# Low halves of the second layer's queries by a TensorE product and ScalarE's cast, with unscaled tokens, ScalarE masks and reordered queries

## The chip, the cores and the metric

The kernel runs on the 8 cores of one Trainium2 chip, one batch element on each core, with no traffic between them. The metric is the device time in microseconds (us) of the slowest core. Cores 0 to 3 are one die, cores 4 to 7 the other.

## The reference

For one batch element (56 tokens x of 128 features, a context of 1500 rows):

```
x = x + tanh(g0) * attention0(layernorm(x), ctx)      # 16 heads of 8, biases, output projection
x = x + tanh(g1) * experts(layernorm(x))              # 8 experts, top 2, only the one of highest index counts
x = x + tanh(g2) * attention1(layernorm(x), ctx)      # layernorm with gain and bias, 16 heads of 64 over one
                                                      # shared key/value head, plus silu(gate) * h @ Wff2
x = x + tanh(g3) * ternary(layernorm(x))              # 8-bit tokens, ternary weights, 3-tap convolution, silu,
                                                      # 8-bit hidden values, ternary weights
```

## The kernel before

Everything is written by hand: the order of the instructions on each engine is the order of the code in the blocks `block.sync`, `gpsimd`, `vector`, `scalar` and `tensor`, and engines wait for each other by semaphores (`E[...]`, and one set per attention, `A0` and `A1`). `done(ins, key)` raises a semaphore, `link(ins)` makes the next VectorE instruction wait for this one, `begun` does not. No scheduler moves anything.

**Start.** SyncE's queue loads the tokens `xs`, three blocks of the transposed context `xT` and `wqN`; ScalarE's queue loads `cols` (identity and biases), `wkT` and `bq0`. TensorE runs eleven idle products (`keep_clock`), then `tokens(0)` transposes the normalised tokens `z`, `keep_clock(WARM_BIAS)` adds one idle product, and then come the query product (`wqN`), the bias product of the split queries (`bq0`), and the key products `keys0(0)`, `keys0(1)`, `keys0(2)`. ScalarE casts each key block to bf16 (`khi`), VectorE takes the rest (`klo`). Queries are split alike (`qs`). Then VectorE takes the row maxima of score blocks (`block_of_maxima`, `mxc<-mxb`), from a ring of two PSUM banks (`mxb`).

**Attention.** For each of 4 head groups and 3 thirds of the context: scores in PSUM (`sc`), exponentials by ScalarE (`P`), products with the values (`acc`). `steps(L)` sets the interleaving. Each group first needs its maxima: `max_row` (TensorE), a copy by ScalarE into the queries (`max_in_q`), then `scores`.

**Experts.** VectorE finds the expert of each token: `disp4` (one column per expert of a half), `dw4` (weights), `routed`. GpSimd multiplies the identity mask `join` with `disp4` into `own4`. TensorE computes the first expert layer (`up(0)` to `up(3)`), the transposed dispatch (`disp_tr`), and `own4_spread`. ScalarE scales the hidden rows (`hact`), VectorE adds them (`h01`, `h23`), TensorE transposes and gathers (`hidden`), VectorE applies relu and masks (`hT`), and the second layer (`down`) follows.

**Second attention's queries.** After the layernorm `tokens(2)` transposes `z`; ScalarE applies gain and bias into `zT`; `queries1(g)` projects the queries of group g into PSUM bank g (`sc`), ScalarE casts them to bf16 (`QS1`), VectorE subtracts this from the bank and keeps the rest (`QB1`, function `low_queries`). Between them TensorE runs score products for the maxima (`max_scores`, `mxb<-KS,QS`), key transpositions and the feed-forward products (`feed`). `keys_values` scales the context's keys and values on VectorE.

**End.** The tokens are quantised to 8 bits (`xq`), TensorE meanwhile runs 14 idle products (`WARM_QUANTISED`). Convolution products (`lin1`) follow, tanh by ScalarE, then VectorE scales and rounds by adding a large constant (`hs`, `ROUND`), subtracts it again with a cast to bf16 (`q2`), TensorE transposes, ScalarE copies (`hqT`), and the last product is `lin2`.

Of the kernel before, what the change touches and what calls it, by code (L numbers as in the profile page):

```python
# [15 lines left out]
HG = H // G  # L16
# [28 lines left out]
WARM_START, WARM_BIAS, WARM_SCALE, WARM_QUERIES, WARM_QUANTISED, WARM_HIDDEN = 11, 1, 4, 1, 14, 10  # L45
# [23 lines left out]
def build(nc, t, out):  # L69
    ctx = ExitStack()  # L70
    with ctx:
# [3 lines left out]
        def sem(name):  # L75
# [75 lines left out]
        x0b, x1b, ln1 = sb("x0b", [BOTH, 128]), sb("x1b", [BOTH, 128]), sb("ln1", [BOTH, 13])  # L151
        zT1 = sb("zT1", [128, BOTH])
# [18 lines left out]
        q2, hqT = sb("q2", [128, FH], bf16), sb("hqT", [128, FC // 2, 128], bf16)  # L171
# [15 lines left out]
            q1_proj q1_hi q1_lo ff_proj ff_tanh ff_ready out1 out1_side xq_ready xq_tr xqT_ready lin1 conv_tanh hq_ready hq_tr  # L187
# [75 lines left out]
        FILLS = ("halves", "ones", "KS0_pad", "MB", "VS0", "KS0", "x0b", "b2", "onesb", "KS1_pad", "KB1_pad", "KB1", "xqT")  # L263
# [61 lines left out]
        def _(pool):  # L325
# [54 lines left out]
            put("xqT", xqT[:], 0.0)  # L380
            nc.gpsimd.tensor_scalar(bvb[:], ones[:, 0:HALF], bv, None, ALU.mult).then_inc(E["wo0_ready"], 1)
# [25 lines left out]
            def low_keys1(c):  # L407
# [6 lines left out]
            pool.wait_ge(E["disp_ready"], 1)  # L414
            nc.gpsimd.tensor_tensor(own4[:], join[0:BOTH, None, :].broadcast_to([BOTH, EH, HALF]),  # L415
                                    disp4[:, :, None].broadcast_to([BOTH, EH, HALF]), ALU.mult).then_inc(E["own4_ready"], 1)
            finished(E["own4_ready"])
# [59 lines left out]
        def _(v):  # L477
# [17 lines left out]
            def layernorm(k, factor, guard, meanwhile=lambda: None):  # L495
# [5 lines left out]
                done(nc.vector.tensor_scalar(w_, var, factor, guard, ALU.mult, ALU.add), "var_ready")  # L501
                link(nc.vector.tensor_scalar(minus, var, -0.5 * factor, -0.5 * guard, ALU.mult, ALU.add))
# [5 lines left out]
                return nc.vector.tensor_scalar(z[:, k, :], xs[:, k, :], mean, r1, ALU.subtract, ALU.mult)  # L508
# [71 lines left out]
            done(layernorm(0, 1.0, EPS), "z_ready")  # L580
            v.wait_ge(cols_in, 16)
# [115 lines left out]

            v.wait_ge(E["up"], 2)
            v.wait_ge(E["hact_ready"], 1)
            done(nc.vector.scalar_tensor_tensor(h01[0:BOTH], bank[1][0:BOTH, :], dw4[:, 1:2], hact[:, 0, :], ALU.mult, ALU.add), "h01_ready")  # L700
            keys_values(1, 2)
# [25 lines left out]
            keys_values(8, NT)  # L727
# [6 lines left out]
            def low_queries(g):  # L734
                v.wait_ge(E["q1_hi"], g + 1)
                done(nc.vector.tensor_tensor(QB1[0:64, g, :], bank[g][0:64, 0:GQ], QS1[0:64, g, :], ALU.subtract), "q1_lo")

            for i in range(6):
                block_of_maxima(A1, 1, i)
# [639 lines left out]
```

## Time and profile before

| what | value |
|---|---|
| median of 3 runs | 110.93 us (109.39 to 115.87) |
| the profiled execution: its own time | 109.13 us |
| its span (slowest cores 0, 1, 4, 5) | 107.3 us; the other cores 106.8 to 107.1 |
| granted TensorE clock | 0.996 to 1.000 on every core |
| TensorE busy | 98.1 us of the span |
| VectorE, ScalarE, GpSimd busy | 73.7, 45.6, 47.4 us |

The profile is one execution, read on core 5. PE is TensorE, PEld its weight loads, DVE VectorE, ACT ScalarE, POOL GpSimd. The span lies 1.83 us below the execution's own time. An fp32 product shows as two PE instructions, a bf16 product or a transposition as one. Durations of neighbouring instructions overlap, so the distance between two starts is often shorter than the duration of the first.

### The profile page before, as it was taken

The numbers are of one execution on the slowest core, as the hardware profiler recorded it, in microseconds if no ns is written. First come the engines' busy times: TensorE is split into PE (matmuls) and PEld (weight loads), VectorE is DVE, ScalarE is ACT, GpSimd is POOL, SyncE is SP. The second block draws the span as 40 slices with busy tenths as digits, with TensorE's granted clock in tenths as the row PEclk, the third lists the DMA queues.
The fourth block names the chain that finished last, engine by engine and source line by source line (L and its number), as shares of the span: only waits on it lengthen the run. The fifth ranks groups of instructions, "written<-read, shape, count | busy, mean of one in ns | idle before, by whom it ended". The sixth has DMA issues, their size and how long they took to land.

```text
span 107.3 us, 2634 instructions; the slowest of 8 cores (106.8 to 107.3 us)
## 1 busy us (share of the span) xinstructions
PE 98.1 (91%) x1029; PEld 64.4 (60%) x1031; DVE 73.7 (69%) x206; ACT 45.6 (43%) x91; POOL 47.4 (44%) x69
## 2 busy tenths in 40 slices
PE   5989999999988999899978999999999999999951
PEld 2345774676757787259936667477477576863520
DVE  1516979969796647879693898987967739265261
ACT  1307669383839200351654538247056273100110
POOL 5698810005840852201327936079769490931000
PEclk9999999999999999999999999999999999999998
DMA  3890368963799999999992000000000000000000
GB/s 59 171 241 30 72 146 240 237 141 78 215 328 291 296 281 234 358 400 177 189 151 48 0 0 0 6 0 0 0 0 6 3 0 0 6 0 0 0 0 11
DMA packets 10183, 11.84 MB, mean 110 GB/s; under 512 B 874, under 2 KB 7090, under 8 KB 10171
## 3 DMA queue, kind: packets, MB, share of 16 engines
q1 hardware_dynamic: 9875, 11.52, 42.2%
q10 hardware_dynamic: 296, 0.15, 0.7%
q8 instruction: 8, 0.13, 0.6%
q14 instruction: 4, 0.03, 0.1%
HBM read 10.49 MB, written 0.03 MB: 98 GB/s over the span
## 4 chain that ended last, share of the span: by engine, by line
PE 70%; DVE 15%; ACT 5%; DMA 4%; issue 3%; SPq 1%; POOL 1%; DVEq 0%; ACTq 0%; POOLq 0%
PE sc L945 28%; PE acc L945 16%; PE mxb L945 13%; PE misc L945 10%; DVE mxc L514 7%; DMA wqN<-in_wqN 4%; ACT P L817 2%; PE misc L1065 2%; SPq L269 1%; DVE klo L591 1%; DVE wqs L718 1%; ACT khi L830 1%; DVE w L540 1%; POOL own L415 1%; DVE hs L775 0%
## 5 line engine op out<-in xcount | busy, mean ns | idle before, releaser
L514 DVE TENSOR_REDUCE mxc<-mxb 112x1 f32<-112x500 f32 x48 | 31.4, 675 | 7.9 <-PE mxb L945 7.1
L817 ACT ACTIVATE P<-sc 125x896 f32<-125x896 f32 x24 | 21.2, 916 | 3.4 <-PE sc L945 2.8
L945 PE MATMUL sc<-QS,KS 128*128 128x224 bf16 x96 | 16.6, 260 | 0.7 <-ACT P L817 0.5
L945 PE MATMUL sc<-idle 128*128 128x512 bf16 x39 | 10.8, 422 | 1.4 <-DVE idle L578 1.2
L945 PE MATMUL acc<-P,KV 125*64 125x224 f32 x96 | 11.7, 365 | 0.0
L945 PEld LDWEIGHTS sc<-QS,KS 128*128 128x128 bf16 x96 | 8.9, 98 | 4.3 <-ACT P L817 1.0
L945 PE MATMUL sc<-QB,KB 96*128 96x224 bf16 x48 | 10.1, 260 | 0.0
L945 PE MATMUL mxb<-khi,QN 128*112 128x500 bf16 x24 | 9.2, 400 | 0.4 <-DVE mxc L514 0.2
L540 DVE TENSOR_TENSOR w<-P 125x448 f32<-125x448 f32 x12 | 7.8, 654 | 2.3 <-ACT P L817 2.3
L945 PE MATMUL mxb<-KS,QS 128*112 128x500 bf16 x24 | 9.0, 396 | 0.0
L945 PEld LDWEIGHTS sc<-idle 128*128 128x128 bf16 x41 | 4.1, 108 | 6.7 <-issue 2.7
L945 PEld LDWEIGHTS acc<-P,KV 125*64 125x64 f32 x96 | 5.8, 136 | 3.0 <-ACT P L817 1.0
L386 POOL TENSOR_SCALAR wo<-woR,cols 128x128 f32<-128x128 f32 x4 | 2.4, 605 | 11.7 <-DMA rows<-in_rows 11.4
L945 PE MATMUL acc<-P,VS 125*32 125x168 f32 (+1 forms) x192 | 7.0, 264 | 0.0
L945 PEld LDWEIGHTS acc<-P,VS 125*32 125x32 f32 x192 | 5.2, 109 | 1.9 <-ACT P L817 1.0
L453 POOL TENSOR_TENSOR quarter<-w 125x448 f32<-125x448 f32 x3 | 3.6, 1215 | 5.5 <-DVE w L540 5.5
L410 POOL TENSOR_TENSOR split<-KV,split 125x256 bf16<-125x256 f32 x3 | 2.0, 671 | 8.2 <-ACT split L872 8.2
L805 ACT CAST QB<-misc 32x224 bf16<-32x224 f32 x4 | 1.3, 337 | 9.7 <-PE misc L945 9.7
L945 PEld LDWEIGHTS sc<-QB,KB 96*128 96x128 bf16 x48 | 4.7, 98 | 0.3
L801 ACT COPY A<-acc 128x224 f32<-128x224 f32 x8 | 2.8, 346 | 4.8 <-PE acc L945 4.7
L945 PEld LDWEIGHTS mxb<-khi,QN 128*112 128x112 bf16 x24 | 3.0, 127 | 3.0 <-DVE mxc L514 1.4
L445 POOL TENSOR_TENSOR taps<-bw,convw 128x512 f32<-128x512 f32 x3 | 4.1, 1360 | 0.2
(254 smaller groups left out, 181.7 us busy)
## 6 DMA issues: line engine op xcount, KB each, us to landing
w<-in_L_ffn_w SPq DMA_DIRECT2D x2, 1024.0 KB
wo<-in_L_xattn_Wo SPq DMA_DIRECT2D x2, 512.0 KB, 13.0
convw<-in_convw SPq DMA_DIRECT2D x1, 768.0 KB, 9.9
xT<-in_ctxT SPq DMA_DIRECT2D x3, 250.0 KB, 5.3
KS<-khi SPq DMA_DIRECT2D x8, 93.8 KB, 3.1
ctxN<-in_ctx SPq DMA_DIRECT2D x1, 672.0 KB
wq<-in_L_xattn_Wq SPq DMA_DIRECT2D x1, 512.0 KB, 5.5
wff<-in_L_xattn_Wff SPq DMA_DIRECT2D x1, 512.0 KB, 6.3
```

Of the source, the lines that this page charges most:

```text
L269: sp.dma_start(dst, src).then_inc(s, 16)
L386: nc.gpsimd.tensor_scalar(wo0[:, j, :], woR[:, G - 1, :], qmask[:, j:j + 1], None, ALU.mult).then_inc(E["wo0_ready"], 1)
L410: nc.gpsimd.tensor_tensor(split[:, ts, DK1:2 * DK1], KV[:, ts, 0:DK1], split[:, ts, 0:DK1], ALU.subtract)\
L445: nc.gpsimd.tensor_tensor(taps[:, k, :], bw1[:], convw[:, k, :], ALU.mult).then_inc(E["tern1"], 1)
L453: nc.gpsimd.tensor_tensor(quarter[:], half[:, 0], half[:, 1], ALU.add).then_inc(quarter_sums, 1)
L514: nc.vector.tensor_reduce(mxc[:, L, g, m, c:c + 1], mxb[i % MAX_RING][0:MQ, 0:CH], AX.X, ALU.max)\
L540: nc.vector.tensor_tensor(pairs[:, g % 2, u], p[:, 0:2], p[:, 2:4], ALU.add).then_inc(paired, 1)
L801: nc.scalar.copy(A[:, g % 2, :], acc[:, 0:GQ]).then_inc(A_["evac"], 1)
L805: nc.scalar.copy(dst[:, g, :], misc[spare:spare + 32, 0:GQ]).then_inc(A_["max_in_q"], 1)
L817: nc.scalar.activation(P[:, n % P_RING].rearrange("p (a k) n -> p a (k n)", a=2), sc[n % SC_RING][0:KT, :, 0:2 * GQ], ACT.Exp, scale=scale ...
L945: return nc.tensor.matmul(dst, lhsT, rhs, start=start, stop=stop, skip_group_check=True, tile_position=pos)
L1065: last = nc.tensor.transpose(inverse_bank(L, g)[:, at:at + BOTH], rec[:, L, g, k:k + 1].broadcast_to([BOTH, 128]), ident[0:BOTH, 0:BOTH])
```

## The change

Five edits, on four engines.

1. **Unscaled tokens.** `layernorm` no longer writes the scaled tokens. It writes `z` as tokens minus mean as soon as the variance is known, and at the end a 56x56 diagonal `diag` (identity times 1/std). `tokens(k)` is a product of `z` with `diag` in place of a transposition. For the second attention the gain and bias are applied by VectorE (between two parts of `keys_values`) in place of ScalarE.
2. **Start.** The idle product `WARM_BIAS` is gone. `keys0(0)` stands ahead of the query product, the bias product `bq0` behind `keys0(2)`.
3. **ScalarE masks.** `own4` is made by four ScalarE instructions (one per column) in place of one of GpSimd; two stand ahead of the first `hact`, two behind it. `disp_tr` no longer waits for `own4`. On VectorE `keys_values(1, 2)` stands ahead of `h01`.
4. **Second attention's queries.** `queries1` of groups 0 and 1 is cut in two halves with maxima products between, and the first half of group 0's queries has a cast of its own. VectorE's `low_queries` is gone: a TensorE product `less_high(g)` adds minus the bf16 queries to the bank (`nidentb` is minus the identity) and ScalarE casts the sum into `QB1`.
5. **End.** `q2` is gone: TensorE transposes the rounded fp32 `hs`, and ScalarE subtracts the constant while it copies (`less_round` as bias). The order of small VectorE steps before `xq` changes: the wait for `rstd0` comes earlier.

```diff
 layernorm:
                 done(nc.vector.tensor_scalar(w_, var, factor, guard, ALU.mult, ALU.add), "var_ready")
+                nc.vector.tensor_scalar(z[:, k, :], xs[:, k, :], mean, None, ALU.subtract)
...
-                return nc.vector.tensor_scalar(z[:, k, :], xs[:, k, :], mean, r1, ALU.subtract, ALU.mult)
+                return nc.vector.tensor_scalar(diag[:, k // 2, :], ident[0:S, 0:S], r1, None, ALU.mult)
 vector, layer 2:
-            keys_values(8, NT)
+            keys_values(8, 9)
+            v.wait_ge(E["zT_tr"], 3)
+            done(nc.vector.tensor_scalar(zT[:, 2, :], misc[:, 0:S], lng[:, 0:1], lng[:, 1:2], ALU.mult, ALU.add), "zT_ready")
+            keys_values(9, NT)
...
-            def low_queries(g):
-                v.wait_ge(E["q1_hi"], g + 1)
-                done(nc.vector.tensor_tensor(QB1[0:64, g, :], bank[g][0:64, 0:GQ], QS1[0:64, g, :], ALU.subtract), "q1_lo")
...
-            link(nc.vector.tensor_scalar(hs[:], hs[:], sc2, ROUND, ALU.mult, ALU.add))
-            done(nc.vector.tensor_scalar(q2[:], hs[:], ROUND, None, ALU.subtract), "hq_ready")
+            done(nc.vector.tensor_scalar(hs[:], hs[:], sc2, ROUND, ALU.mult, ALU.add), "hq_ready")
 scalar:
+            def own_masks(first, end):
+                for e in range(first, end):
+                    done(nc.scalar.activation(own4[:, e, :], join[0:BOTH], ACT.Identity, scale=disp4[:, e:e + 1]), "own4_ready")
+            own_masks(0, 2)
             a.wait_ge(E["dw_ready"], 1)
             scaled_hidden(0)
+            own_masks(2, EH)
             scaled_hidden(1)
...
+            def low_queries(g):
+                a.wait_ge(E["q1_less"], g + 1)
+                done(nc.scalar.copy(QB1[0:64, g, :], bank[g][0:64, 0:GQ]), "q1_lo")
 tensor:
-                done(nc.tensor.transpose(dst, z[:, k, :], ident[0:S, 0:S]), "zT_tr")
+                done(mm(dst, z[:, k, :], diag[:, k // 2, :]), "zT_tr")
...
+            def less_high(g):
+                pe.wait_ge(E["q1_hi"], g + 2)
+                done(mm(bank[g][0:64, 0:GQ], nidentb[0:64, 0:64], QS1[0:64, g, :], start=False, pos=(0, 0)), "q1_less")
...
-                last = nc.tensor.transpose(bank[2].bitcast(bf16)[:, c * 128:c * 128 + 128], q2[:, c * 128:c * 128 + 128], identb[:])
+                last = nc.tensor.transpose(bank[2][:, c * 128:c * 128 + 128], hs[:, c * 128:c * 128 + 128], ident)
```

Three places show how instructions move. First TensorE at the start of the program, before the change (`cols` holds the identity, `sc` the PSUM banks of the keys, `wqN` and `wq` query weights, `bq` the queries' bias, `mxb` the maxima's banks):

```order
L945 MATMUL sc<-idle 128x512 x11
L955 MATMUL misc<-cols,z 128x56
L945 MATMUL sc<-idle 128x512
L945 MATMUL sc<-zT,wqN 128x56
L945 MATMUL acc<-bq 96x224
L945 MATMUL sc<-xT,wkT 128x500 x2
L945 MATMUL mxb<-khi,QN 112x500
L945 MATMUL sc<-xT,wkT 128x500
L945 MATMUL acc<-zT,wq 96x56 x4
```

One idle product, the query product and the bias product stand between the tokens and the first key product. The same place after the change:

```order
L960 MATMUL sc<-idle 128x512 x11
L960 MATMUL misc<-diag,z 128x56
L960 MATMUL sc<-xT,wkT 128x500
L960 MATMUL sc<-zT,wqN 128x56
L960 MATMUL sc<-xT,wkT 128x500
L960 MATMUL mxb<-khi,QN 112x500
L960 MATMUL sc<-xT,wkT 128x500
L960 MATMUL acc<-bq 96x224
L960 MATMUL acc<-zT,wq 96x56 x4
```

The first key product now follows the tokens at once, the query product comes second, and the bias product has moved behind the last key product. Second, ScalarE in the experts, before the change (`L,rt` the gate's exponentials, `hact` the scaled hidden rows, `moec` holds the transposed dispatch, `own4b` the spread masks):

```order
L881 ACTIVATE L,rt<-L,rt 120x8
L886 ACTIVATE hact<-sc,dw 120x512 x2
L892 COPY moec<-misc 32x64
L894 COPY own4b<-sc 128x256
L872 CAST split<-KV 125x4x64 x2
```

There ScalarE has only the two scalings between the gate and the dispatch's copy. After the change (`own` is `own4`):

```order
L874 ACTIVATE L,rt<-L,rt 120x8
L885 ACTIVATE own<-moec,disp 120x64 x2
L879 ACTIVATE hact<-sc,dw 120x512
L885 ACTIVATE own<-moec,disp 120x64 x2
L879 ACTIVATE hact<-sc,dw 120x512
L894 COPY moec<-misc 32x64
L896 COPY own4b<-sc 128x256
```

Two masks now stand ahead of each scaling. Third, TensorE from the second attention's queries to its seventh maxima product, before the change (`sc0`, `sc1` hold the queries' banks, `split` the keys to be transposed, `wff1` the feed-forward weights):

```order
L945 MATMUL sc0<-zT,wq1 64x56 x16
L945 MATMUL mxb0<-KS1,QS1 112x500
L945 MATMUL mxb1<-KS1,QS1 112x500
L1224 MATMUL misc<-identb,split 128x125 x4
L945 MATMUL sc1<-zT,wq1 64x56 x8
L945 MATMUL mxb0<-KS1,QS1 112x500
L945 MATMUL sc1<-zT,wq1 64x56 x8
L945 MATMUL mxb1<-KS1,QS1 112x500
L945 MATMUL acc<-zT,wff1 64x56 x4
...
L945 MATMUL mxb1<-KS1,QS1 112x500
L945 MATMUL acc<-zT,wff1 64x56 x8
L945 MATMUL mxb0<-KS1,QS1 112x500
```

Two maxima products wait behind all queries of groups 0 and 1. After the change:

```order
L960 MATMUL sc0<-zT,wq1 64x56 x8
L960 MATMUL mxb0<-KS1,QS1 112x500
L960 MATMUL sc0<-zT,wq1 64x56 x4
L960 MATMUL mxb1<-KS1,QS1 112x500
L960 MATMUL sc0<-zT,wq1 64x56 x4
L1238 MATMUL misc<-identb,split 128x125 x4
L960 MATMUL sc1<-zT,wq1 64x56 x8
L960 MATMUL mxb0<-KS1,QS1 112x500
L960 MATMUL sc0<-QS1,nidentb 64x224 x2
...
L960 MATMUL sc1<-QS1,nidentb 64x224 x2
L960 MATMUL mxb1<-KS1,QS1 112x500
L960 MATMUL acc<-zT,wff1 64x56 x8
```

The first maxima product now stands behind half the queries, and four products with `nidentb` have come in, two behind the third maxima product and two ahead of the sixth.

## Rows read from the trace of the kernel before

**Rows 1.** The page's part 1: busy us, share, instructions by engine.

```profile
PE 98.1 (91%) x1029; PEld 64.4 (60%) x1031; DVE 73.7 (69%) x206; ACT 45.6 (43%) x91; POOL 47.4 (44%) x69
```

**Rows 2.** All engines by time, core 5: start, us, engine, line, tiles, shapes, count.

```profile
5.97 0.27 PE L955 MATMUL misc<-cols,z 56*128 56x56 f32 x1
...
6.60 0.40 PE L945 MATMUL sc<-zT,wqN 128*128 128x56 f32 x2
...
6.93 0.61 PE L945 MATMUL acc<-bq 4*96 4x224 f32 x2
...
7.47 1.94 PE L945 MATMUL sc<-xT,wkT 128*128 128x500 f32 x4
...
9.26 0.30 ACT L843 ACTIVATE qn<-sc,cols 128x56 bf16<-128x56 f32 x1
...
9.67 1.00 PE L945 MATMUL sc<-xT,wkT 128*128 128x500 f32 x2
...
10.51 0.81 PE L945 MATMUL acc<-zT,wq 128*96 128x56 f32 x8
...
10.71 0.68 ACT L830 ACTIVATE khi<-sc,cols 128x500 bf16<-128x500 f32 x1 [0.57 <-PE sc L945]
...
11.35 0.34 ACT L847 CAST qs<-acc 96x224 bf16<-96x224 f32 x1
...
12.61 0.68 DVE L514 TENSOR_REDUCE mxc<-mxb 112x1 f32<-112x500 f32 x1
```

**Rows 3.** DMA issues, core 5: count, KB, us from issue's start to landing.

```profile
wkT<-in_wkT ACTq DMA_DIRECT2D x1, 64.0 KB, 5.1
```

**Rows 4.** ScalarE's queue by time, core 5: the issue of `wkT`.

```profile
1.16 0.44 ACTq L834 DMA_DIRECT2D wkT<-in_wkT  x1
```

**Rows 5.** All engines by time, core 5, in the experts' stage.

```profile
44.66 0.22 DVE L689 TENSOR_SCALAR disp<-moec,rt 120x4 f32<-120x4 f32 x1
...
44.99 0.68 DVE L693 TENSOR_SCALAR dw<-disp,rt 120x4 f32<-120x4 f32 x1
45.03 0.61 POOL L415 TENSOR_TENSOR own<-moec,disp 120x256 bf16<-120x256 f32 x1 [3.21 <-DVE disp L689]
...
45.70 1.27 ACT L886 ACTIVATE hact<-sc,dw 120x512 f32<-120x512 f32 x2 [1.65 <-DVE dw L693]
...
47.42 0.87 DVE L706 SCALAR_TENSOR_TENSOR h<-sc,dw,hact 120x256 f32<-120x256 f32 x2
```

**Rows 6.** Chain that ended last, core 5, second attention's queries: start, us, what.

```profile
56.67 1.15 PE sc L945 x32
...
57.87 0.60 PE mxb L945 x2
...
59.31 0.35 PE mxb L945
...
63.03 0.29 PE misc L945 x2
...
64.69 0.21 PE mxb L945
...
65.96 0.78 PE sc L945 x8
```

**Rows 7.** VectorE by time, core 5: low halves of the queries; quantised tokens.

```profile
62.88 0.67 DVE L736 TENSOR_TENSOR QB<-sc,QS 64x224 bf16<-64x224 f32 x2
...
97.98 0.28 DVE L771 TENSOR_SCALAR xq<-z,fs 56x128 f32<-56x128 f32 x1
```

**Rows 8.** Chain that ended last, core 5, the kernel's end.

```profile
95.04 3.71 PE sc L945 x18
...
103.35 0.30 DVE q L783
...
103.70 0.30 PE sc L1316 x2
104.03 0.38 ACT hqT L937
```

More of the change, by code:

```diff
@@ L579, in _ @@
             v.wait_ge(x_in, 16)
-            done(layernorm(0, 1.0, EPS), "z_ready")
-            v.wait_ge(cols_in, 16)
+            done(layernorm(0, 1.0, EPS, lambda: v.wait_ge(cols_in, 16)), "z_ready")
             v.wait_ge(E["qn_proj"], 1)
@@ L695, in _ @@
             done(nc.vector.tensor_tensor(mine, mine, tgates[0:BOTH, 2:3], ALU.mult), "mine_ready")
+            keys_values(1, 2)
             v.wait_ge(E["up"], 2)
@@ L821, in _, with tokens @@
             mine = rt[:, 5:6]
-            def tokens(k, src, gain=False):
+            def tokens(k, src):
                 a.wait_ge(E["zT_tr"], k + 1)
-                done(nc.scalar.activation(zT[:, k, :], src, ACT.Identity, bias=lng[:, 1:2], scale=lng[:, 0:1]) if gain else
-                     nc.scalar.copy(zT[:, k, :], src), "zT_ready")
+                done(nc.scalar.copy(zT[:, k, :], src), "zT_ready")
             def high_keys(c):
@@ L936, in _ @@
             a.wait_ge(E["hq_tr"], 1)
-            done(nc.scalar.copy(hqT[:].rearrange("p c n -> p (c n)"), bank[2].bitcast(bf16)[:, 0:FC // 2 * 128]), "hqT_ready")
+            a.wait_ge(fill, filled["less_round"])
+            done(nc.scalar.activation(hqT[:].rearrange("p c n -> p (c n)"), bank[2][:, 0:FC // 2 * 128], ACT.Identity, bias=less_round[:]),
+                 "hqT_ready")
         @block.tensor
@@ L1238, in _, with queries1 @@
             pe.wait_ge(E["zT_ready"], 3)
-            def queries1(g):
-                for j in range(HG):
+            def queries1(g, heads=range(HG)):
+                for j in heads:
                     for lo in (0, HALF):
-                        last = mm(bank[g][lo:lo + DK1, j * S:j * S + S], wq1[:, g * HG + j, :], zT[:, 2, :], pos=(0, lo))
+                        last = mm(bank[g][lo:lo + DK1, j * S:j * S + S], wq1[:, g * HG + j, :], zT[:, 2, :], start=(j == 0), stop=False,
+                                  pos=(0, lo))
                 done(last, "q1_proj")
+            def less_high(g):
+                pe.wait_ge(E["q1_hi"], g + 2)
+                done(mm(bank[g][0:64, 0:GQ], nidentb[0:64, 0:64], QS1[0:64, g, :], start=False, pos=(0, 0)), "q1_less")
             def feed(c):
@@ L1268, in _ @@
             feed(1)
+            less_high(2)
+            less_high(3)
             max_scores(A1, 1, 5)
```

74 lines of the change are left out of this document (40 added, 34 removed).

## The prediction

> **What bounds the kernel now.** I read the busy shares first, then the chain of waits of the slowest cores, then the instructions by time at the five places that the edits touch. TensorE is busy for 98.1 of 107.3 us and VectorE for 73.7 [rows 1], so the first question at each place is whether TensorE's own work ends last, and the second is what it waits for where it doesn't. The answers differ by place. At the start the chain runs over the key products to the third cast (`khi`, 10.71), VectorE's remainders, and the maxima that begin at 12.61 [rows 2]. In the experts it runs over the masks of GpSimd at 45.03 and the scaled hidden rows [rows 5]. From 56.67 to 63.03, in the second attention's queries, it is TensorE alone, without one VectorE piece [rows 6]. At the end it is a ladder of short steps on three engines [rows 8].
>
> **Start.** The token product takes two instructions, like the query product (0.40), where the transposition took 0.27 [rows 2]. It starts at 5.97 as before, since the eleven idle products ahead of it stay, and ends at about 6.4. The first key product can follow at once if its weights are there: `wkT` is issued at 1.16 and lands 5.1 later, at 6.26 [rows 3, 4]. Before, an idle, a query and a bias product stood there and it began at 7.47. One key product takes 1.94 / 2 = 0.97, the query product 0.33 (6.60 to 6.93), and the maxima product between the second and third key product 0.26 (7.47 + 1.94 = 9.41 to 9.67) [rows 2]. So the third begins at 6.40 + 0.97 + 0.33 + 0.97 + 0.26 = 8.93 in place of 9.67: 0.74 earlier. The bias product (6.93 to 7.47: 0.54) now lies behind it, so the split queries' products begin at 8.93 + 0.84 + 0.54 = 10.31 and not at 10.51: only 0.2 earlier. The maxima need both: by the keys they come 0.74 earlier, by the query cast (11.35, ends 11.69) 0.2 plus whatever of the 0.92 from there to 12.61 was waiting for VectorE's third key remainder [rows 2]. Since the key cast ends at 11.39 and a remainder of 500 columns follows, most of the 0.92 was waiting. I take **-0.65**, with ends 0 and -0.8. What follows (the stacked key transfers are issued after the casts and move with them) keeps its distance. The earlier unscaled `z` and the shorter last step gain nothing here: the idle products cover them.
>
> **Experts.** The wait of `disp_tr` for GpSimd's `own4` goes, and the next wait is for ScalarE, which must now make four masks around the two scalings. The nearest row to a mask is the 56-column activation with one per-partition operand, 0.30 [rows 2]; started back to back I count 0.27 each. Two masks from 44.93 (behind `disp`, 44.66 + 0.22) end at 45.48; the first scaling (1.27 / 2 = 0.64) ends at 46.1, two more masks at 46.65, the second scaling at 47.28, against 45.70 + 1.27 = 46.97 before [rows 5]. VectorE began `h23` only at 47.42, since a `keys_values` step stood ahead of it; that step now lies earlier. So `h23` begins at about 47.33: **-0.1**. The ends are -0.4 (masks at half the price) and +0.3 (`dw` no earlier, masks at 0.36).
>
> One row decides part of this. `dw` took 0.68 while GpSimd's mask instruction ran from 45.03 to 45.64, and `disp`, of the same shape, took 0.22 [rows 5]. The Trainium skill, "SBUF — State Buffer", section "SBUF: two separate sides", says that VectorE and GpSimd share a pair of ports under an exclusive lock held for a whole instruction, so that the other one blocks; the trace agrees, with 0.68 against 0.22. By that rule `dw` is ready 0.46 earlier without GpSimd and the term is -0.1; if `dw` stayed at 0.68, the first scaling would begin at 45.70 again and the term would be about +0.1.
>
> **Layernorm to queries.** One VectorE step of 56x128 (0.28, by the like one of [rows 7]) is put ahead, the last step shrinks to 56 columns, the product is 0.13 longer than the transposition [rows 2], and VectorE in place of ScalarE applies gain and bias. I take +0.1, ends 0 and +0.4 (0.28 + 0.13, nothing given back).
>
> **Queries.** Here TensorE gets more work and is the bound. Four products of 224 columns: eight such take 0.78 [rows 6], so 0.39. A maxima product takes 0.35 between fp32 products, 0.21 between bf16 products, and the first two in a row took 0.60 [rows 6]; now they stand apart, 0.70, while the third and the sixth get a bf16 neighbour, about -0.1 together. The first waits for a cast of half the queries and the key transposition for keys made later by VectorE: 0.05 each. Sum: 0.39 + 0.10 - 0.10 + 0.10 = +0.5. What is saved, VectorE's two pairs of subtractions of 0.67 each, begins at 62.88 [rows 7], when the last maxima are taken and `max_row` (63.03) is about to start; it hides behind TensorE. The casts that replace it are ScalarE's, which then waits for `max_row`. So with the layernorm **+0.6** at the first scores, ends +0.1 (the earlier first maxima pay) and +1.1 (ScalarE late, below).
>
> **End.** Quantising the tokens hides: `xq` is done at 97.98 + 0.28 = 98.26, but TensorE's idle products last until 95.04 + 3.71 = 98.75 [rows 7, 8], so the reordered small steps are worth nothing. The second rounding is on the path: from `q2` at 103.35 to the transpositions at 103.70 are 0.35 that go. Against it, two fp32 transpositions of 128 columns in place of bf16 ones (0.30), +0.1 (bounds 0 and 0.30, the price again), and a copy with a bias operand, +0.05 on 0.38 [rows 8]. **-0.2**, ends -0.35 and 0.
>
> **Sum.** -0.65 - 0.1 + 0.6 - 0.2 = -0.35: 109.13 - 0.35 = 108.8 us for an execution like the profiled one. That execution lies 1.8 below the median of the runs shown (110.93), and the forecast on the median's scale is 110.6. The ends add up to -1.45 and +1.4.
>
> **Rivals.**
> - *VectorE was the bound after all* and its relief counts: 4 subtractions, 1.34, come off, the added products hide. Then queries and layernorm are -1.3 and the sum is -0.65 - 0.1 - 1.3 - 0.2 = -2.25: 106.9, or 108.7 on the median's scale. For it: VectorE has a maximum to take before every `max_row`. Against it: no VectorE piece between 56.67 and 63.03 in the chain. 0.09.
> - *The reorder pays for its products*: the first maxima begin some 0.45 earlier and the query term is 0. Sum -0.95, 108.2 (110.0). 0.15.
> - *ScalarE becomes the bound in the queries*. It gets four casts more and one cut in two: five times 0.30 to 0.34 [rows 2], 1.6 in all, each in strict order between key copies. If half lands on the path, +0.8: sum +0.45, 109.6 (111.4). 0.17.
> - *TensorE loses its clock at the start*, the case on the other side. The idle product behind the tokens is gone and the first key product now waits for `wkT`, which has only 0.14 of slack (6.26 against 6.40). If on some core it lands so late that TensorE drops to 1.2 GHz, the key and query products of [rows 2], 3 x 0.97 + 0.33 + 0.54 + 0.64 = 4.4, take twice as long: no gain of 0.65 and up to 4.4 lost, about half of it on the path; sum +0.3 + 2.2 = +2.5, 111.6 (113.4). It decides only where TensorE stands idle there for longer than at its other waits, which left the granted clock at 1.000 (0.996 on core 5). The Trainium skill, "TensorE: Matmul & The Clock Gate", Part 1, says that the low level is the default and that idleness brings it back; no row here shows a fall in mid-kernel. 0.06.
>
> **How the numbers follow.** The forecast (sum within half a microsecond of -0.35) has 0.51; 0.02 is left for the unforeseen. A measurement of this kernel can tell about 2%, 2.2 us, from no change. Forecast, paying reorder and ScalarE lie within it; the relief of VectorE reaches its edge (108.7), the lost clock is beyond it. So faster 0.09, within 2% 0.83, slower 0.08. The range is 108.3 to 112.2: upwards the ends' +1.4 on the median, downwards the ends' -1.45 (109.5) and most of the 1.5 by which the lowest of the runs shown (109.39) lies below their median.
>
> **What would show it.** Right: first key product near 6.4, maxima from about 11.9; `dw` near 0.2; `own4_spread` waiting for ScalarE; `max_row` some 0.6 later relative to the end of `down`; no rounding step ahead of the last transpositions. Wrong: `max_row` earlier relative to `down`; TensorE waiting for ScalarE's casts between feed products; key products of 0.8 per pass; the second attention shorter between `max_row` and its last product, which I hold at the same length.

## The result and the profile after

The kernel after takes 115.57 us (median of 4 runs, 114.89 to 116.08); the kernel before, run beside it, takes 110.78 us (109.39 to 115.87). The ratio is 1.05, its 95% interval 1.0426 to 1.0575: 5% slower, where 110.6 and a fall of 0.3 us were forecast, and above the top of the range, 112.2. Medians here are over all executions, ratios over those that were neither slower on one die nor over 1.5% above the fastest of their kernel, and counts of core executions leave out only four (two of the kernel before, one each of "old layernorm" and "split alone") in which all four cores of one die were granted less than 0.96.

The loss shows first in the line of the granted clock. The page of the profiled execution (core 4, span 113.1 us, own time 114.89), parts 1 and 2:

```profile
PE 104.6 (92%) x1034; PEld 67.9 (60%) x1036; DVE 72.5 (64%) x204; ACT 47.6 (42%) x99; POOL 46.9 (41%) x69
...
PEclk9999999999999999999955555999999999999997
```

TensorE counts 6.5 us more busy time than in [rows 1] for five more instructions. Five slices of the clock, from some 57 us on, stand at half. Spans and granted clock by core, same execution:

```profile
core 0: 107.8 us, clock 1.000
...
core 4: 113.1 us, clock 0.933
```

Cores 1, 2, 4 and 7 lost the clock and four kept it; in the other executions they were other cores, 18 of 32 in all. So one execution shows the kernel with and without the loss. The same stretches on core 4 (columns: window, its length, busy us of TensorE, its weight loads, VectorE, ScalarE, GpSimd with counts, granted clock, DMA share, GB/s):

```profile
54.00:57.00 3.00, 1.79 (x22) 1.19 (x21) 2.55 (x12) 0.74 (x3) 0.32 (x1) 1.00 0.71 116
57.00:70.50 13.50, 13.47 (x107) 8.26 (x108) 5.64 (x10) 4.76 (x15) 5.92 (x5) 0.50 0.00 1
...
72.00:80.00 8.00, 8.00 (x67) 5.21 (x66) 6.47 (x12) 4.42 (x7) 3.44 (x4) 1.00 0.01 2
```

and on core 0:

```profile
57.00:70.50 13.50, 13.30 (x148) 8.41 (x148) 9.66 (x18) 7.46 (x18) 7.02 (x8) 1.00 0.24 39
```

In the same 13.5 us core 4 runs 107 TensorE instructions and core 0 runs 148, both busy nearly all the time: core 4 at 1.2 GHz, core 0 at 2.4. On core 2 the low clock ended some 3 us earlier. Between 54 and 57 us TensorE was busy for 1.79 of 3 us (1.77 on core 0, which kept its clock). Its waits there, core 4 by time (the last bracket is idle time and what ended it):

```profile
54.33 0.38 PE L960 MATMUL sc<-wqs,ones 128*128 128x2 f32 x2 [0.26 <-DVE wqs L716]
...
56.03 0.68 PE L960 MATMUL sc<-zT,wq 128*64 128x56 f32 x16 [0.52 <-DVE zT L727]
57.03 0.67 PE L960 MATMUL mxb<-KS,QS 128*112 128x500 bf16 x1 [0.32 <-ACT QS L917]
```

Before, the 0.58 ahead of the queries was the one larger wait there on nearly every core; core 5 of the kernel before:

```profile
56.67 1.15 PE L945 MATMUL sc<-zT,wq 128*64 128x56 f32 x32 [0.58 <-ACT zT L825]
```

Now there are three, the last behind only half the queries; the maxima product that ends it already takes 0.67, where core 0 takes 0.42.

Core 0 shows what the edits do without the loss. Times of the same work, core 5 of before against core 0 of after:

| point in the program | before | after, core 0 | gained (−) or lost since the point above | forecast | after, core 4 |
|---|---|---|---|---|---|
| maxima behind the start (`mxc`) | 12.61 | 11.68 | −0.93 | −0.65 | 11.69 |
| first product of `down` | 49.00 | 48.00 | −0.07 | −0.1 | 48.02 |
| first queries, second attention | 56.67 | 56.01 | +0.34 | +0.1 | 56.03 |
| `max_row` | 63.03 | 63.75 | +1.38 | +0.5 | 68.14 |
| output product of that attention | 91.74 | 92.38 | −0.08 | 0 | 97.69 |
| last VectorE step | 105.04 | 105.61 | −0.07 | −0.2 | 110.92 |

So a core that keeps its clock loses 0.57 where −0.35 was forecast, and a core that loses it for 13.6 us another 5.3. The pair of cores matters in two rows: core by core the maxima come 0.25 to 0.96 earlier, 0.57 in the median, and from the queries to `max_row` core 6 of the kernel after loses 1.13, not 1.38.

The start, core 0 by time, answers to [rows 2]:

```profile
5.72 0.42 PE L960 MATMUL misc<-diag,z 56*128 56x56 f32 x2
...
6.08 1.10 PE L960 MATMUL sc<-xT,wkT 128*128 128x500 f32 x2
...
11.68 1.86 DVE L513 TENSOR_REDUCE mxc<-mxb 112x1 f32<-112x500 f32 x3
```

The order works: the first key product is at 6.08 in place of 7.47. On three cores it waits for `wkT`, for 0.21, 0.74 and, on core 5, 0.73:

```profile
6.96 1.10 PE L960 MATMUL sc<-xT,wkT 128*128 128x500 f32 x2 [0.73 <-DMA wkT<-in_wkT]
```

There the maxima come at 12.36, 0.25 earlier; over the eight cores they begin between 11.52 and 12.36, before between 12.10 and 12.64. The clock did not fall there.

The experts, core 0, answer to [rows 5]:

```profile
43.73 0.22 DVE L687 TENSOR_SCALAR disp<-moec,rt 120x4 f32<-120x4 f32 x1
...
43.99 0.59 ACT L885 ACTIVATE own<-moec,disp 120x64 bf16<-120x64 f32 x2 [0.87 <-DVE disp L687]
44.06 0.29 DVE L691 TENSOR_SCALAR dw<-disp,rt 120x4 f32<-120x4 f32 x1
...
45.74 0.10 PEld L960 LDWEIGHTS sc<-own,onesb 120*128 120x128 bf16 x1 [0.86 <-ACT hact L879]
```

Two masks take 0.59 (forecast 0.54), `dw` takes 0.29 without GpSimd's masks beside it (0.68 before), and the spread waits for ScalarE.

The second attention's queries, chain that ended last, core 0 (start, us, what), answer to [rows 6]:

```profile
57.11 0.42 PE mxb L960
57.52 0.38 PE sc L960 x8
57.90 0.35 PE mxb L960
58.25 0.38 PE sc L960 x8
...
59.91 0.31 PE sc L960 x2
60.21 0.35 PE mxb L960
```

The pair of products with minus the queries takes 0.31, and a maxima product next to it still 0.35.

### The profile page after: what moved, and what is told of

The parts are those of the page before. It is cut to its first block, busy times and chain, and to the rows that moved or that the text cites. A ratio compares the mean times of both kernels' runs of the same rounds, so it can differ in the third digit from the quotient of the medians.

```text
span 113.1 us, 2649 instructions; the slowest of 8 cores (107.6 to 113.1 us)
## 1 busy us (share of the span) xinstructions
PE 104.6 (92%) x1034; PEld 67.9 (60%) x1036; DVE 72.5 (64%) x204; ACT 47.6 (42%) x99; POOL 46.9 (41%) x69
## 3 DMA queue, kind: packets, MB, share of 16 engines
q1 hardware_dynamic: 9875, 11.52, 39.2%
## 4 chain that ended last, share of the span: by engine, by line
PE 75%; DVE 13%; ACT 5%; issue 3%; POOL 0%; DVEq 0%; ACTq 0%; POOLq 0%
PE sc L960 31%; PE acc L960 17%; PE mxb L960 14%; PE misc L960 10%; DVE mxc L513 6%; ACT P L811 2%; PE misc L1080 2%; ACT own L885 1%; ACT hact L879 1%; DVE w L539 1%; POOL lnw L348 0%; PE misc L1238 0%; ACT hqT L951 0%; PE sc L1342 0%; DVE hT L710 0%
## 5 line engine op out<-in xcount | busy, mean ns | idle before, releaser
L960 PE MATMUL sc<-QS,KS 128*128 128x224 bf16 x96 | 17.3, 266 | 0.7 <-ACT P L811 0.5
L960 PE MATMUL sc<-idle 128*128 128x512 bf16 x38 | 11.3, 450 | 1.4 <-DVE idle L577 1.2
L960 PE MATMUL mxb<-KS,QS 128*112 128x500 bf16 x24 | 11.3, 486 | 0.3 <-ACT QS L917 0.3
L960 PE MATMUL sc<-QB,KB 96*128 96x224 bf16 x48 | 10.8, 271 | 0.0
L960 PEld LDWEIGHTS mxb<-KS,QS 128*112 128x112 bf16 x24 | 3.3, 145 | 2.8 <-issue 1.3
L960 PE MATMUL sc<-zT,wq 128*64 128x56 f32 x64 | 4.3, 296 | 0.5 <-DVE zT L727 0.5
```

Of the source, the lines that this page charges most:

```text
L960: return nc.tensor.matmul(dst, lhsT, rhs, start=start, stop=stop, skip_group_check=True, tile_position=pos)
```

## The experiments

The theory after the result: waits of TensorE around the second attention's layernorm bring its clock down. The rival: the edits' work does it, or the load of all cores. Four kernels went first.

**All waits filled.** On the kernel after:

```diff
-            keep_clock(WARM_SCALE)
+            keep_clock(WARM_SCALE + 1)
...
-            keep_clock(WARM_QUERIES)
+            keep_clock(WARM_QUERIES + 1)
             tokens(2, misc[:, 0:S])
+            keep_clock(2)
...
+            keep_clock(1)
             pe.wait_ge(E["tr_evac"], 4)
             max_scores(A1, 1, 0)
```

> The kernel after, with five idle products more on TensorE: one more ahead of the weights' mean, one more ahead of the tokens, two between the tokens and the queries, one ahead of the first maxima product. Theory (TensorE's short waits around the second attention's layernorm bring its clock to half): every core is granted 0.99 or more, no slice at 0.5 near 57 us, and the time is 109 to 111 us, since the five idle products (0.21 each) lie mostly in waits: the kernel after less the 5.5 us that the half clock cost. Rival (the clock falls for another reason, such as the load of all cores at once): three or four cores stay at 0.93, and the time is 115 to 116 us.

Measured: 110.14 us against 109.58, ratio 1.0042 (0.9988 to 1.0095), 0.994 or more on every core of the profiled execution. Five idle products more make the kernel 5 us faster, though one of ten executions still has a fallen core (0.955). The rival falls: the edits' work and the load of all cores are the same as in the kernel after.

**Waits opened in the kernel before.**

```diff
-            keep_clock(WARM_SCALE)
+            keep_clock(1)
```

> The kernel before, with one idle product in place of four ahead of the weights' mean, none of the five edits. Theory (short waits): a wait of about 0.65 us opens ahead of the mean, some cores fall to half clock near 57 us and are granted about 0.93, time 114 to 116 us. Rival (the five edits' added work brings the clock down, not the waits): every core at 0.99 or more, time within 0.5 us of the kernel before.

Measured: 111.44 us, ratio 1.0147 (1.0007 to 1.0287); 22 of 32 core executions were granted 0.968 to 0.984. The wait on core 7:

```profile
55.38 0.38 PE L945 MATMUL sc<-wqs,ones 128*128 128x2 f32 x2 [0.72 <-DVE wqs L718]
```

and its clock behind it, by window:

```profile
57.00:58.00 1.00, 1.00 (x32) 0.94 (x32) 0.41 (x4) 0.75 (x2) 0.35 (x1) 1.00 1.23 208
59.00:61.00 2.00, 2.00 (x22) 1.33 (x20) 0.95 (x2) 0.92 (x2) 1.91 (x2) 0.50 0.97 133
62.00:63.00 1.00, 1.00 (x11) 0.50 (x10) 0.61 (x1) 0.81 (x2) 1.00 (x1) 1.00 0.00 0
```

The clock falls in the same stretch with none of the five edits, so a wait suffices. But it is back in under 4 us, where the kernel after needs 13.6 on most fallen cores, and costs 1.7 us: the cause was right, the size was not. What makes the low clock last was open from here on.

**Queries whole again.** On the kernel after, `queries1(0)` and `queries1(1)` ahead of the first two maxima products:

```diff
-            queries1(0, range(2))
-            queries1(1, range(2))
+            queries1(0)
+            queries1(1)
             pe.wait_ge(E["tr_evac"], 4)
             max_scores(A1, 1, 0)
-            queries1(0, range(2, HG))
             max_scores(A1, 1, 1)
-            queries1(1, range(2, HG))
...
```

> The kernel after, with the queries of groups 0 and 1 projected whole again ahead of the first two maxima products; the products with minus the queries and ScalarE's casts of the low halves stay. It takes away the wait of 0.32 us ahead of the first maxima product, and leaves the waits ahead of the mean (0.26) and of the queries (0.52). Theory in the form that the wait ahead of the first maxima tips the clock: every core 0.99 or more, 110 to 111 us. Theory in the form that the layernorm's waits suffice: three or four cores stay near 0.93, 115 us. In either case, on a core that keeps its clock the distance from the first queries to max_row tells whether the split costs time: 7.7 us as in the kernel after if not, less if it does.

Measured: 110.09 us, ratio 1.0021 (0.9966 to 1.0076), 0.994 or more on every core of the profiled execution. Without the split and its wait the loss is nearly gone, as in the first form of the theory, but not wholly: two of ten executions have a core at 0.94 and 0.933, so a long fall is possible without the split. The distance from the queries to `max_row` is 7.55, but that number misleads: this kernel casts the queries ahead of the keys on ScalarE, and TensorE then waits 0.55 for GpSimd's keys, which no other kernel does.

**Old layernorm.** On the kernel after, the second attention's layernorm as before (scaled tokens, a transposition, ScalarE's gain and bias):

```diff
+                if k == 2:
+                    return nc.vector.tensor_scalar(z[:, k, :], xs[:, k, :], mean, r1, ALU.subtract, ALU.mult)
                 return nc.vector.tensor_scalar(diag[:, k // 2, :], ident[0:S, 0:S], r1, None, ALU.mult)
...
```

> The kernel after, with the second attention's layernorm as in the kernel before: scaled tokens, a transposition, gain and bias by ScalarE; the start keeps the unscaled tokens. It takes away the wait ahead of the mean (0.26) and leaves 0.32 ahead of the first maxima. Theory in the form that the layernorm's waits tip the clock: every core 0.99 or more, 110 to 111 us. In the form that the split queries do: three or four cores near 0.93, 115 us. On a core that keeps its clock, the first queries come 0.3 us earlier relative to the end of down, which is what the unscaled tokens cost there.

Measured: 115.31 us (114.97 to 121.68), 14 of 40 core executions below 0.96: the split keeps the loss without the new layernorm. The second expectation missed: the first queries still stand 8.01 behind `down` on core 0, as in the kernel after (7.67 before). The unscaled tokens are not what costs 0.34 there. GpSimd is, as VectorE's variance (`lnw`) and GpSimd's power behind it show, first before, then after, both core 0:

```profile
54.17 0.15 DVE L501 TENSOR_SCALAR lnw<-lnw 56x1 f32<-56x1 f32 x1
...
54.46 0.54 POOL L347 TENSOR_TENSOR lnw<-lnw,halves 56x1 f32<-56x1 f32 x1 [1.68 <-DVE lnw L501]
```

```profile
53.14 0.14 DVE L499 TENSOR_SCALAR lnw<-lnw 56x1 f32<-56x1 f32 x1
...
53.76 0.54 POOL L348 TENSOR_TENSOR lnw<-lnw,halves 56x1 f32<-56x1 f32 x1 [2.02 <-DVE lnw L499]
```

It begins 0.29 behind the variance before, 0.62 after, and 0.63 with the old layernorm too.

Edit 4 is still whole here, and gain and bias are back on ScalarE. On every core that kept its clock `max_row` (`misc<-nidentb,MB`) comes 7.49 or 7.50 behind the first queries; core 0 of the old layernorm:

```profile
56.12 0.68 PE L963 MATMUL sc<-zT,wq 128*64 128x56 f32 x16 [0.58 <-ACT zT L912]
...
63.61 0.27 PE L963 MATMUL misc<-nidentb,MB 112*32 112x112 bf16 x2
```

The next four ask which part of edit 4 costs what, and what holds GpSimd.

**Edit 4 undone.** The kernel after with the second attention's queries, their casts and VectorE's `low_queries` of before:

```diff
-            queries1(0, range(2))
-            queries1(1, range(2))
+            queries1(0)
+            queries1(1)
...
-            less_high(0)
-            less_high(1)
...
+            low_queries(0)
+            low_queries(1)
```

> The kernel after, with edit 4 undone as a whole: the second attention's queries, their order, ScalarE's casts and VectorE's subtractions as in the kernel before; the other edits stay. Theory (edit 4 is the loss: its split tips the clock, its products with minus the queries and its casts cost 1.2 us on every core): every core 0.99 or more, max_row 6.4 us behind the first queries (7.7 in the kernel after, 6.4 before), span 106.4 to 106.8, time 108.6 to 109.0 us. Rival (VectorE's load matters there, so that its subtractions coming back cost what the products did): max_row 7 us or more behind the first queries, no better than the run with whole queries, 109.8 us.

Measured: 109.13 us in the profiled execution, spans 106.9 to 107.4; the median is 110.45 (ratio 1.0032, 0.9938 to 1.0126), since 4 of 32 core executions fell to 0.984. None fell below 0.96. So the loss belongs to edit 4. The time lies above the expected one: `max_row` comes 6.66 behind the first queries, not 6.4. The 0.29 above before is the wait ahead of the first maxima: VectorE now applies gain and bias between the keys, ScalarE's key cast comes later, and the query cast behind it (core 0):

```profile
57.89 0.60 PE L957 MATMUL mxb<-KS,QS 128*112 128x500 bf16 x2 [0.31 <-ACT QS L922]
```

In the kernel after the first query cast stands ahead of the key cast, so this cost does not carry over to it.

**The split alone.** On the kernel before, halves with maxima products between and the first cast of half a group; nothing else.

```diff
-            queries1(0)
-            queries1(1)
+            queries1(0, range(2))
+            queries1(1, range(2))
             pe.wait_ge(E["tr_evac"], 4)
             max_scores(A1, 1, 0)
+            queries1(0, range(2, HG))
             max_scores(A1, 1, 1)
+            queries1(1, range(2, HG))
...
```

> The kernel before, with only the split of edit 4: queries of groups 0 and 1 in halves with maxima products between and the first cast of half a group; VectorE still takes the low halves, and none of the other edits. Theory in the form that the wait ahead of the first maxima product (0.2 to 0.4 us) tips the clock by itself: some cores at 0.93 to 0.98 in most executions, 112 to 115 us. Rival (the split needs the later layernorm too): every core 0.99 or more, and the time within 0.4 us of the kernel before.

Measured: 111.24 us (110.16 to 117.1), ratio 1.0072 (0.9969 to 1.0175); one of 32 core executions fell below 0.96, or five of 40 with the execution that is left out (0.909 to 0.952 on one die). The split alone seldom tips the clock, but neither expectation holds: even the fastest execution takes 110.16. On core 0, which kept it, `max_row` comes 7.16 behind the first queries, 0.8 more than before; over the cores that kept it in this stretch, 7.02 to 7.32, with waits of 0.20 to 0.52 ahead of the first maxima. TensorE there:

```profile
56.84 0.68 PE L948 MATMUL sc<-zT,wq 128*64 128x56 f32 x16 [0.58 <-ACT zT L825]
57.87 0.37 PE L948 MATMUL mxb<-KS,QS 128*112 128x500 bf16 x1 [0.36 <-ACT QS L916]
58.17 0.45 PE L948 MATMUL sc<-zT,wq 128*64 128x56 f32 x8
58.55 0.42 PE L948 MATMUL mxb<-KS,QS 128*112 128x500 bf16 x1
58.90 0.45 PE L948 MATMUL sc<-zT,wq 128*64 128x56 f32 x8
59.27 0.39 PE L1227 MATMUL misc<-identb,split 125*128 125x125 bf16 x4
```

The first maxima product begins 1.03 behind the queries' start. Before, with all queries ahead of it, that was 57.87 − 56.67 = 1.20 [rows 6]. Half the work bought 0.17. Then a pair of maxima that took 0.44 together takes 0.30 + 0.35, and sixteen queries that took half of 1.15, and now stand behind the first maxima, take 0.38 + 0.37: −0.17 + 0.21 + 0.75 is the 0.8.

**One idle product**, ahead of the first maxima of the kernel after:

```diff
+            keep_clock(1)
             pe.wait_ge(E["tr_evac"], 4)
             max_scores(A1, 1, 0)
```

> The kernel after, with one idle product ahead of the first maxima product and nothing else. Theory in the form that this one wait of 0.32 us tips the clock: every core 0.99 or more, 109.9 to 110.3 us, with one product of 0.2 us more. Rival (the sum of the waits from the mean to the maxima decides, 1.1 us before and 0.8 with the idle product): some cores still at 0.93, 115 us.

Measured: 112.92 us (110.22 to 115.19). Two executions have one fallen core each, two have none; over the latter alone the ratio is 1.0063 (0.9942 to 1.0184). So neither expectation is whole; nearer is the rival, in which more than this wait counts. On core 0 the idle product itself came late, though no data hold it:

```profile
57.49 0.38 PE L960 MATMUL sc<-idle 128*128 128x512 bf16 x1 [0.89 <-issue]
```

**A small GpSimd step** where the masks stood, on the run without edit 4 and with the old layernorm:

```diff
+            pool.wait_ge(E["disp_ready"], 1)
+            nc.gpsimd.tensor_tensor(unused[:], ones[:, 0:8], ones[:, 8:16], ALU.mult).then_inc(E["unused"], 1)
+            finished(E["unused"])
             low_keys1(0)
             low_keys1(1)
...
```

> The run without edit 4, with the second attention's layernorm of the kernel before as well, and one small GpSimd product of 8 columns, used by nobody, where GpSimd's masks stood. In the kernel after and in the run with the old layernorm GpSimd's power for the second attention's 1/std began 0.62 us behind VectorE's variance, against 0.29 before. Theory (GpSimd's program lost an instruction there, and the delay hangs on where the power stands in its program): 0.29 again, the queries 0.3 us earlier, every core 0.99 or more, 108.2 to 108.6 us. Rival (the delay comes from what the other engines do at that time): 0.62 stays, 108.6 to 109.0 us.

Measured: 108.55 us (108.49 to 108.58), ratio 0.9887 (0.9812 to 0.9961). The variance and the power, core 0:

```profile
53.40 0.14 DVE L503 TENSOR_SCALAR lnw<-lnw 56x1 f32<-56x1 f32 x1
...
53.69 0.54 POOL L349 TENSOR_TENSOR lnw<-lnw,halves 56x1 f32<-56x1 f32 x1 [1.35 <-DVE lnw L503]
```

0.29 again, by a step that nobody uses. The 0.34 moved to the key step ahead of it: GpSimd stood idle for 0.70 there and not 0.36, where it costs nothing.

Three more priced the remaining parts.

**The start alone**, edit 2 on the kernel before (tokens still scaled and transposed):

```diff
-            keep_clock(WARM_BIAS)
+            pe.wait_ge(c_in, 16)
+            keys0(0)
             pe.wait_ge(E["zT_ready"], 1)
...
```

> The kernel before, with edit 2 alone: no idle product behind the tokens, first key product ahead of the query product, bias product behind the last key product; the tokens are still scaled and transposed. Theory (the start's gain of 0.96 us in the kernel after is the order's, and reaches the end where the second attention's queries are left alone): maxima after the third at 11.7, last product 0.9 us earlier, 108.5 to 108.8 us. Rival (the gain needs the unscaled tokens, or is met later by a wait at an unmoved place such as a load): 0.3 us or less, 109.2 us.

Measured: 108.55 us (108.45 to 110.12), ratio 0.99 (0.9851 to 0.995). The last step of its slowest core starts at 104.53 (105.04 before, core 5), half a microsecond earlier and not the 0.9 expected:

```profile
104.53 0.34 DVE L786 SCALAR_TENSOR_TENSOR xs<-misc,fs,xs 56x128 f32<-56x128 f32 x1 [1.34 <-PE misc L945]
```

One edit gives what the best combination gives.

**The layernorm's waits filled**, the four idle products of the first experiment without the one ahead of the maxima.

> The kernel after, with four idle products in the layernorm's waits (one ahead of the mean, one ahead of the tokens, two between tokens and queries) and none ahead of the first maxima product, the counterpart of the run with one idle product there. Theory in the form that the sum of the waits decides: like that run, some executions with a core at 0.93 and some with none, 110.2 or 115 us. Rival (one place alone decides): every execution on one side, as in the kernel after (115) or in the run with all five idle products (110.1).

Measured: 110.01 us (109.86 to 116.55), ratio 1.003 (0.9972 to 1.0087); one execution of ten has fallen cores, two of them. Filling these waits does nearly as much as filling all.

**Products with minus the queries, without the split**, on the run with the small GpSimd step:

```diff
             max_scores(A1, 1, 2)
+            less_high(0)
+            less_high(1)
+            max_scores(A1, 1, 3)
             queries1(3)
-            max_scores(A1, 1, 3)
...
```

> The run with the small GpSimd step (no edit 4, old layernorm), with the second half of edit 4 put back: the four products with minus the queries on TensorE and ScalarE's casts of the low halves, the queries whole. It prices that half by itself. If the four products cost what they take in the kernel after (two pairs of 0.30) and ScalarE is not late: max_row 7.0 to 7.1 us behind the first queries (6.48 without), 109.0 to 109.2 us, and the clock kept. If ScalarE's four casts become the bound: 7.3 us or more, with TensorE waiting for casts ahead of the third or sixth maxima product. If VectorE's relief counts: 6.5 us or less, 108.5 us.

Measured: 108.97 us in the profiled execution, against 108.58 without; the median is 109.85 (108.93 to 120.93). `max_row` comes 6.83 behind the queries on every core. Without, it comes 6.48 behind on core 0, but 6.36 on six of the eight cores: +0.47. TensorE, core 0:

```profile
59.00 0.38 PE L964 MATMUL sc<-QS,nidentb 64*64 64x224 bf16 x2
59.30 0.42 PE L964 MATMUL mxb<-KS,QS 128*112 128x500 bf16 x1
```

No wait for ScalarE shows. This half costs somewhat more than the 0.39 forecast for its products; VectorE's relief bought nothing.

**What makes the low clock last.** So far kernels without any part of edit 4 mostly fell to 0.97 or 0.98, those with it to 0.93 or 0.95. Two kernels add one half each to the kernel before with the wait opened. First the products with minus the queries:

```diff
-            keep_clock(WARM_SCALE)
+            keep_clock(1)
...
             max_scores(A1, 1, 2)
+            less_high(0)
+            less_high(1)
+            max_scores(A1, 1, 3)
             queries1(3)
-            max_scores(A1, 1, 3)
```

> The kernel before with one idle product in place of four ahead of the mean, and with the second half of edit 4: products with minus the queries on TensorE, ScalarE's casts of the low halves; the queries whole. With the wait alone 22 of 32 core executions fell to 0.97 to 0.985, for 3.4 us. Theory (waits begin the fall, the work of edit 4 makes it last): as many cores fall, now to 0.93 to 0.95, 115 to 116 us. Rival (the length belongs to the split, or to how the fall begins): they fall to 0.98 again, 111.4 to 112.2 us, which is the run with the wait alone and 0.4 us for the products.

Measured: 113.97 us (111.13 to 115.62); 18 of 32 core executions at 0.968 to 0.984, two below 0.96 (0.937 and 0.933). Core 7 by window:

```profile
57.00:60.00 3.00, 3.00 (x37) 2.23 (x36) 0.99 (x4) 0.92 (x3) 2.44 (x3) 0.50 1.24 186
61.00:62.00 1.00, 1.00 (x16) 0.61 (x17) 0.92 (x2) 0.71 (x3) 1.00 (x1) 1.00 0.60 118
```

Short again in 18 of 20: the theory that any part of edit 4 makes it last falls for this half. Then the split:

```diff
-            keep_clock(WARM_SCALE)
+            keep_clock(1)
...
-            queries1(0)
-            queries1(1)
+            queries1(0, range(2))
+            queries1(1, range(2))
             pe.wait_ge(E["tr_evac"], 4)
             max_scores(A1, 1, 0)
+            queries1(0, range(2, HG))
             max_scores(A1, 1, 1)
+            queries1(1, range(2, HG))
...
```

> The kernel before with one idle product in place of four ahead of the mean, and with the split of edit 4 alone (VectorE takes the low halves). Theory (the work of edit 4 makes the fall last, the split too): most cores fall, to 0.93 to 0.95, 115 to 116 us. Rival (only the products with minus the queries make it last): most fall to 0.98, 111.8 to 112.6 us, the run with the wait alone and 0.8 us for the split.

Measured: 115.52 us (114.94 to 116.71), ratio 1.0569 (1.0524 to 1.0614); 27 of 48 core executions below 0.96, nine at 0.969 to 0.979. Core 7 by window:

```profile
58.00:70.00 12.00, 12.00 (x102) 7.70 (x102) 6.67 (x13) 3.51 (x10) 5.62 (x5) 0.50 0.01 3
71.00:72.00 1.00, 1.00 (x12) 0.88 (x10) 0.56 (x2) 0.60 (x2) 0.38 (x1) 1.00 0.00 0
```

One wait and the split, and none of the other edits, give the whole loss of the kernel after (1.05). Waits begin it; the split makes it last, mostly. The length varies: of the profiled execution's six fallen cores two stay low for 13.6 us, three for some 7 and one for under 4, and the border of 0.96 is rough (core 1's 0.955 holds a fall at the start as well).

All kernels together: idle times of TensorE from the mean to the first maxima, as most cores of the profiled execution show them, and core executions by granted clock. The kernels ran on several chips, the last two on the same one.

| kernel | wait ahead of mean, tokens, queries, maxima | split | below 0.96 | 0.96 to 0.99 | of |
|---|---|---|---|---|---|
| after | 0.26, –, 0.52, 0.32 | yes | 18 | 0 | 32 |
| old layernorm | –, 0.43, 0.58, 0.20 | yes | 14 | 0 | 40 |
| wait opened, split | 0.72, –, 0.58, – or 0.20 | yes | 27 | 9 | 48 |
| split alone | –, –, 0.58, 0.36 | yes | 1 | 2 | 32 |
| one idle product | 0.26, –, 0.52, – | yes | 2 | 0 | 32 |
| layernorm's waits filled | –, –, –, 0.20 | yes | 2 | 0 | 80 |
| all waits filled | none | yes | 1 | 0 | 80 |
| wait opened | 0.72, –, 0.58, – | no | 0 | 22 | 32 |
| wait opened, products | 0.72, –, 0.58, – | no | 2 | 18 | 32 |
| edit 4 undone | 0.26, –, 0.52, 0.31 | no | 0 | 4 | 32 |
| whole queries | 0.27, –, 0.52, – | no | 2 | 1 | 80 |
| before | –, –, 0.58, – | no | 1 | 27 | 424 |
| start alone; small GpSimd step | –, –, 0.58, – | no | 0 | 0 | 112 |

Two rows differ by edit 4 alone and have the same waits to 0.01: "after" and "edit 4 undone". With it 18 of 32 fall, all below 0.96, without it four, all to 0.984. With equal waits the falls are both more frequent and longer, and since the products alone did not make them last, the split acts otherwise than by a longer wait.

## Why the prediction failed, step by step

- **The failed step is the rival on the clock.** It was looked for at the start alone, at 0.06, and the sentence that no row shows a fall in mid-kernel closed the matter. It fell in the second attention's queries, for 13.6 us on most fallen cores, worth 5.3 there. Nor did its condition hold, a wait longer than those that left the clock at 1.000: the three waits of 0.26, 0.52 and 0.32 are each shorter than the 0.58 of before. Shown: filling the waits takes the fall away in nearly all executions, opening one in the kernel before brings it, and with the split it lasts and costs the whole 5%. The waits could have been forecast: the working had the maxima behind half the queries wait for a cast, and booked 0.05 as time, never as idleness. The Trainium skill, "TensorE: Matmul & The Clock Gate", Part 1, says that the low level is the default and that activity releases it. The trace agrees in that waits stand ahead of the fall; the release does not show in the busy share, since 13.47 us busy of 13.50 were granted half.
- **Queries, +0.5: +1.38 on core 0, +1.13 on core 6.** The mis-sized term is the split, booked at +0.10 (the waits) with −0.10 and +0.10 for the maxima; alone it measured +0.66 to +0.96 on cores that kept their clock there. The four products measured +0.47; 0.39 was booked for them and 0.1 less for their neighbours, which does not show. The two add up: 0.66 + 0.47 = 1.13, or 7.49 in place of 6.36, the distance on most cores that kept their clock wherever edit 4 is whole, with gain and bias on either engine. What core 0 has above that begins ahead of the first maxima, which stand 1.10 behind its first queries and 0.88 on core 6; its cause is open.
- **Layernorm, +0.1: +0.34.** The unscaled tokens cost nothing measurable here. The loss is GpSimd's late power, an effect of edit 3 in a stage in which it changes nothing.
- **Start, −0.65: −0.93** on core 0 against core 5 of before, −0.25 on core 5, which waited for `wkT`, and −0.57 in the median core by core, near the forecast. The slack of 0.14 was as thin as said, without harm to the clock. Alone, the edit is worth 0.5 us on the slowest core. The rival's fall at the start does happen, but with the old order. In the profiled execution of the opened wait with the products, core 4 waited for the query weights:

```profile
6.89 0.40 PE L945 MATMUL sc<-zT,wqN 128*128 128x56 f32 x2 [0.85 <-DMA wqN<-in_wqN]
7.22 0.61 PE L945 MATMUL acc<-bq 4*96 4x224 f32 x2
7.76 3.24 PE L945 MATMUL sc<-xT,wkT 128*128 128x500 f32 x4
```

  The two key passes then took 3.24 in place of 1.94 [rows 2]. The new order has the key products ahead of that load.
- **Experts, −0.1: −0.07**, with `dw` at 0.29, nearer to 0.22 than to 0.68. Right.
- **End, −0.2: −0.07.** Rounding took away 0.33 from `hs` to the transpositions (2.40 to 2.07), but these take 0.45 as fp32 (0.30), the copy 0.48 (0.38), and the last product comes 0.26 later behind them, where +0.15 were booked:

```profile
104.01 0.45 PE sc L1342 x2
104.49 0.48 ACT hqT L951
...
105.11 0.40 PE misc L960 x4
```

- **VectorE was not the bound**: right, its relief bought nothing in any run. **ScalarE** did not become the bound either.
- **Slips of the working** that decide nothing: the granted 0.996 is core 4's, not core 5's; the paying reorder's −0.95 drops the layernorm's 0.1 too (−0.85 with it); 110.93 + 1.4 is 112.3, not 112.2; and 0.64 of the 4.4 in the rival on the clock stands in no row of the start.

## What to carry to other kernels

Before work of TensorE is cut into smaller pieces that wait for another engine, add up its idle time in the stretch around and look at which idle products are there: a granted clock of 1.00 does not say how near a fall the kernel stands. Price a reorder by the wait behind it, not by the work ahead of it. And run the parts alone: the one good edit, the start's order, was worth 1% and lay hidden under the loss.

## What was not expected of the hardware

- The low clock lasts up to 13.6 us with the split and mostly under 4 us without it, at the same place and with TensorE busy all the while. What in the split holds it low, and why cores with the same waits differ (core 0 of the kernel after waited longest for its first maxima, 0.42, and kept its clock), stays open. A long fall without the split is rare but on record: two of 80 with whole queries, two of 32 with the products.
- The kernel before falls too, on 27 of 424 core executions to about 0.98; with the start's order changed, on none of 80. That these falls lie at the start fits the late load of the query weights above, and two more kernels with the old order show such a fall behind that wait (core 3 of the split alone, core 1 of the opened wait with the split); none of the kernel's own profiled executions shows one.
- A delay of 0.34 us of GpSimd moves from one of its instructions to another when an unused step is put into its program. What it consists of was not tried.
- An idle product without any data to wait for stood 0.89 us late on one core. So the wait that the profile put down to ScalarE's cast may in part be TensorE's own: with the split alone the cast had ended at 57.32 + 0.25 = 57.57, and the product began at 57.87. On core 0 of the kernel after the cast ended at 56.49 + 0.25 = 56.74, and the product began at 57.11.
